# Two of eight top-layer x products moved to the tail, flag sums moved to VectorE, first two units paired

### Which function is being tuned?

```python
sr = enc(er_W1, ...)   # h = gelu(ln(x @ W1.T)); h @ W2.T -> (1024, 4, 512)
si = enc(ei_W1, ...)
...                    # attention, output projection -> attn_r, attn_i
R = einsum('bnd,ned->bne', attn_r, int_Wr) - einsum('bnd,ned->bne', attn_i, int_Wi)
I = einsum('bnd,ned->bne', attn_r, int_Wi) + einsum('bnd,ned->bne', attn_i, int_Wr)
phase = arctan2(Ii*Rj - Ri*Ij, Ri*Rj + Ii*Ij)        # per pair i, j of the four tokens
f = cos(phase) * strength[..., None]
sup_r = einsum('bijd,bjd->bd', f, R); sup_i = einsum('bijd,bjd->bd', f, I)
...                    # divided by their norm
mr = sup_r @ meas_Mr.T - sup_i @ meas_Mi.T
mi = sup_r @ meas_Mi.T + sup_i @ meas_Mr.T
z = gelu(ln(sqrt(mr**2 + mi**2) @ post_W.T + post_b))
h = relu(concat([z, r_x], 1) @ W_top1 + b_top1)       # r_x part: (1024, 2048) x (2048, 512)
h = relu(h @ W_top2 + b_top2)
y = h @ W_top3
```

### What was edited?

The batch tiles are blended in the order 0, 1, 4, 5, 6, 7, 2, 3. The first TX phase makes the x products of two of its four tiles only; the words of x of the other two (tiles 2 and 3) are stored to DRAM, and so are the words of W_top1 that the second TX phase makes. In the last two rounds of the blend loop these words come back (4 MB of x in place of the output projection's weights, 8 units of 1 MB per tile through the ring), and TensorE makes each tile's products in up to three groups. The sums of zero flags, made by GpSimd before, are made by VectorE. The first two units of the first G1 phase are loaded, split and multiplied quarter by quarter in turn. Renamed semaphores are left out of the diff.

```diff
+ORDER = (0, 1, 4, 5, 6, 7, 2, 3)
+LATE = 2
+LATE_UNITS = {NT - 2: (((0, 0), (0, 1), (1, 0)), ((1, 1), (2, 0), (2, 1), (3, 0), (3, 1)), ()),
+              NT - 1: (((0, 0), (3, 1)), ((0, 1), (1, 1), (1, 0), (2, 0)), ((3, 0), (2, 1)))}
+    _p["tiles"] = HT - LATE if _p.get("half") == 0 else HT
...
+        def store_words(sp, base, m):
+            for q in range(4):
+                sp.wait_ge(wl_ready, 4 * (base + m) + q + 1)
+                for z, words in enumerate((w_hi, w_lo)):
+                    sp.dma_start(dram["wtx_words"][m, z, :, q * QC:(q + 1) * QC], words[:, q, :].bitcast(F32))\
+                        .then_inc(tx_stored[q], 16)
...
         def first_quarter(sp, q):
-            sp.dma_start(w_raw[:, 0, q * QC:(q + 1) * QC], dram["w1r"][0, :, q * QC:(q + 1) * QC])\
-              .then_inc(quarter_loaded[q], 16)
+            for u in range(2):
+                sp.dma_start(w_raw[:, u, q * QC:(q + 1) * QC], dram["w1r"][u, :, q * QC:(q + 1) * QC])\
+                  .then_inc(quarter_loaded[q] if q < 3 else w_loaded[u], 16)
...
+                    if ph["kind"] == "TX" and ph["half"]:
+                        if i or e:
+                            store_words(sp, ph["unit"], 2 * i + e - 1)
+                        if (i, e) == (1, 1):
+                            store_words(sp, ph["unit"], 2 * i + e)
+                    elif ph["kind"] == "TX" and (i, e) == (1, 1):
+                        for t in range(LATE):
+                            for z, words in enumerate((x_hi, x_lo)):
+                                sp.dma_start(dram["late_x"][t, z].rearrange("p (k c) -> p k c", k=KT),
+                                             words[:, :, (HT - LATE + t) * P:(HT - LATE + t + 1) * P].bitcast(F32))\
+                                    .then_inc(late_x_stored, 16)
...
                     def hi(q):
+                        if ph["kind"] == "TX" and ph["half"]:
+                            act.wait_ge(tx_stored[q], 32 * (m + 1))
...
+                    if ph is PHASES[0] and first:
+                        if e == 0:
+                            for q in range(4):
+                                for unit in range(2):
+                                    slot = (2 * q + unit) % 4
+                                    pe.wait_ge(wl_ready, 2 * q + unit + 1)
...
-                        for j in (1, 2, 3, 0) if late_bank else range(4):
+                        for j in (1, 2, 3, 0) if late_bank else range(ph.get("tiles", 4) if ph["kind"] == "TX" else 4):
...
+                elif kind == "tx":
+                    sp.dma_start(ring_r[:, slot, :], dram["wtx_words"][a, b]).then_inc(ring_loaded[slot], 16)
...
+                if (i, kind, a, b) == (NT - 1, "int", 3, 1):
+                    sp.wait_ge(S["o_done"], 8 * NT)
+                    for t in range(LATE):
+                        for z in range(2):
+                            sp.dma_start(wo[t][z][:, :], dram["late_x"][t, z]).then_inc(late_x_loaded, 16)
...
-            for t in range(NT):
-                pool.wait_ge(S["mask_made"], t + 1)
-                for f, c, apart in PAIRS:
-                    pool.tensor_tensor(pair_zero[:, f:f + c, :], zero[:, 0:c, :],
-                                       zero[:, apart:apart + c, :], ALU.add).then_inc(S["pair_zero_made"], 1)
...
             def tail_x1(t):
-                dve.wait_ge(S["x1_loaded"], 16 * t + 16)
+                late = t - (NT - LATE)
+                if late < 0:
+                    dve.wait_ge(S["x1_loaded"], 16 * t + 16)
+                else:
+                    dve.wait_ge(S["tx_done"], 8 * late + 8)
+                    dve.wait_ge(S["h1_ready"], t)
...
-                dve.tensor_tensor(x1[:, :], x1[:, :], b_top1, ALU.add).then_inc(S["x1_biased"], 1)
+                dve.tensor_tensor(x1[:, :], x1[:, :] if late < 0 else bank[late][:, :], b_top1, ALU.add)\
+                   .then_inc(S["x1_biased"], 1)
...
             def zeros(t):
-                if t:
-                    dve.wait_ge(S["pair_zero_made"], 3 * t)
                 dve.wait_ge(S["n2_ready"], t + 1)
+                c.wait(c.k)
                 dve.tensor_scalar(zero[:, :, :].rearrange("p n d -> p (n d)"), t0, TINY, None,
                                   ALU.is_equal).then_inc(S["mask_made"], 1)
+                dve.wait_ge(S["mask_made"], t + 1)
+                for f, k, apart in PAIRS:
+                    c.step(dve.tensor_tensor(pair_zero[:, f:f + k, :], zero[:, 0:k, :], zero[:, apart:apart + k, :],
+                                             ALU.add))
...
+            def late_x(t, group):
+                late = t - (NT - LATE)
+                x = [wo[late][e][:, :].rearrange("p (k c) -> p k c", k=KT).bitcast(F32R) for e in range(2)]
+                for m, z in LATE_UNITS[t][group]:
+                    at = LATE_AT[(t, m, z)]
+                    w = unit(t + 2, "tx", m, z, True).rearrange("p (k c) -> p k c", k=4).bitcast(F32R)
+                    if at == 0 and late == 0:
+                        pe.wait_ge(late_x_loaded, 32 * LATE)
+                        pe.wait_ge(S["ri_ready"], N * NT - 1)
+                    for kt in range(4):
+                        for e in range(2 - z):
+                            mm = pe.matmul(bank[late][:, :], x[e][:, 4 * m + kt, :], w[:, kt, :],
+                                           start=at + kt + e == 0, stop=(at, kt, e) == (7, 3, 1 - z))
+                    mm.then_inc(S["tx_done"], 1)
```

More of the change, by code:

```diff
@@ L42 @@
 HT = HALF // P
+ORDER = (0, 1, 4, 5, 6, 7, 2, 3)
+LATE = 2
+LATE_UNITS = {NT - 2: (((0, 0), (0, 1), (1, 0)), ((1, 1), (2, 0), (2, 1), (3, 0), (3, 1)), ()),
+              NT - 1: (((0, 0), (3, 1)), ((0, 1), (1, 1), (1, 0), (2, 0)), ((3, 0), (2, 1)))}
+LATE_AT = {(t, *u): k for t, groups in LATE_UNITS.items() for k, u in enumerate(sum(groups, ()))}
 KT = IN // P
@@ L71 @@
     _unit += _p["units"]
-    _acc += HT if _p["kind"] == "TX" else KT
-    _store += {"G1": 0, "G2": KT, "TX": HT // 2}[_p["kind"]]
+    _p["tiles"] = HT - LATE if _p.get("half") == 0 else HT
+    _acc += _p["tiles"] if _p["kind"] == "TX" else KT
+    _store += {"G1": 0, "G2": KT, "TX": _p["tiles"] // 2}[_p["kind"]]
 UNITS = _unit
@@ L234, in encode @@
         xl_ready = sem("xl_ready")
+        late_x_stored = sem("late_x_stored")
+        tx_stored = [sem(f"tx_stored{q}") for q in range(4)]
         consts = sem("consts")
@@ L239, in encode @@
         s_hi_made = sem("s_hi_made")
[L240 to L243, removed]
+        split_loaded = [sem(f"split_loaded{i}") for i in range(2)]
+        split_stored = [sem(f"split_stored{i}") for i in range(2)]
         sum_loaded = [sem(f"sum_loaded{i}") for i in range(2)]
         sum_stored = [sem(f"sum_stored{i}") for i in range(2)]
-        pre_hi = sem("pre_hi")
-        pre_lo = sem("pre_lo")
         sum_made = sem("sum_made")
-        qkv_hi = sem("qkv_hi")
-        qkv_lo = sem("qkv_lo")
+        split_hi = sem("split_hi")
+        split_lo = sem("split_lo")
         dev_ready = sem("dev_ready")
@@ L379, in load @@
                     if ph is PHASES[0] and first:
+                        if e:
+                            sp.wait_ge(wl_ready, 7)
                         return
@@ L438, in scalar, with split_first, split_w @@
         def scalar(act):
[L439 to L443, removed]
+            def split_first(q):
+                for u in range(2):
+                    k = 2 * q + u
+                    if q < 3:
+                        act.wait_ge(quarter_loaded[q], 32)
+                    else:
+                        act.wait_ge(w_loaded[u], 16)
+                    if k >= 4:
+                        act.wait_ge(w_used, k - 3)
+                    act.copy(w_hi[:, k % 4, :], w_raw[:, u, q * QC:(q + 1) * QC]).then_inc(wh_ready, 1)
+            def split_w(slot, u_base, i, q):
+                if q == 0:
                     act.wait_ge(w_loaded[slot], 16 * i + 16 * (u_base // 2 + 1))
-                if not first_unit:
-                    act.wait_ge(w_used, 8 * i + (4 * u_base + q - 3))
+                act.wait_ge(w_used, 8 * i + (4 * u_base + q - 3))
                 act.copy(w_hi[:, q, :], w_raw[:, slot, q * QC:(q + 1) * QC]).then_inc(wh_ready, 1)
@@ L472, in scalar @@
                 if kt % 4 == 1:
-                    split_w(0, 0, 0, kt // 4, True)
+                    split_first(kt // 4)
             act.wait_ge(vecs_loaded, 16)
@@ L479, in step @@
                     u, m = ph["unit"] + e, 2 * i + e
-                    more = not (last and e == 1)
+                    more = not (last and e == 1) and not (ph is PHASES[0] and first and e == 0)
                     def hi(q):
+                        if ph["kind"] == "TX" and ph["half"]:
+                            act.wait_ge(tx_stored[q], 32 * (m + 1))
                         if more:
@@ L492, in step @@
                             for z in range(2):
-                                act.wait_ge(pre_stored[z], 16 * EARLY_JOBS // 2)
```

(74 more changed lines are left out.)

38 lines of the change are left out of this document (18 added, 20 removed).

### What does the profiler show before the change?

How to read it: one execution, slowest core, us unless ns; L and a number is a source line. 1 busy time by engine, 2 the same in 40 slices (tenths; PEclk the granted TensorE clock), 3 DMA queues, 4 the chain that set the end, 5 groups by cost and what they waited for, 6 DMA issues and landing times.

```text
span 2925.8 us, 33169 instructions
## 1 busy us (share of the span) xinstructions
PE 2840.5 (97%) x11792; PEld 2187.2 (75%) x11792; DVE 1822.7 (62%) x2615; ACT 1166.6 (40%) x1796; POOL 102.9 (4%) x65
## 2 busy tenths in 40 slices
PE   8999999999999999999999999999999999999975
PEld 7888887888888888887888888888875555666643
DVE  5554553355533655443435777877775888888985
ACT  4434443344323443244335555555552222333322
POOL 0000000000000000000021000000000101111110
PEclk9999999999999999999999999999999999999987
DMA  7932234532344223445883223223247788888872
GB/s 283 383 126 101 100 111 151 175 109 100 112 143 147 101 92 123 146 128 190 290 321 119 87 72 111 98 94 115 101 183 288 277 335 315 320 326 317 319 264 83
DMA packets 170983, 530.85 MB, mean 181 GB/s; under 512 B 12544, under 2 KB 78208, under 8 KB 123904
## 3 DMA queue, kind: packets, MB, share of 16 engines
q1 hardware_dynamic: 101120, 493.76, 46.8%
q10 hardware_dynamic: 68736, 35.66, 4.1%
q0 software_dynamic: 1024, 0.07, 0.0%
HBM read 431.92 MB, written 97.52 MB: 181 GB/s over the span
## 4 chain that ended last, share of the span: by engine, by line
PE 84%; DVE 6%; DMA 5%; ACT 3%; issue 1%; SPq 0%; ACTq 0%; DVEq 0%
PE bank L748 44%; PE bank L1728 11%; PE bank L1659 11%; PE bank L1675 5%; PE bank L1751 5%; PE bank L1688 4%; DMA w_raw<-w2r 2%; PE bank L1808 2%; ACT k_st L999 1%; DMA w_raw<-w1r 1%; PE bank L1702 1%; PE bank L1829 1%; DVE work L1281 1%; DVE w_lo L589 1%; PE bank L1630 1%
## 5 line engine op out<-in xcount | busy, mean ns | idle before, releaser
L589 DVE TENSOR_TENSOR w_lo<-w_raw,w_hi 128x512 fp32r<-128x512 f32 x544 | 370.1, 690 | 722.9 <-ACT w_hi L448 722.0
L448 ACT CAST w_hi<-w_raw 128x512 fp32r<-128x512 f32 x544 | 329.9, 617 | 435.4 <-PE bank L748 194.7
L748 PE MATMUL bank<-x_hi,w_hi 128*128 128x512 f32 x1024 | 400.4, 391 | 11.9 <-DVE w_lo L589 11.8
L748 PE MATMUL bank<-h_hi,w_hi 128*128 128x512 f32 x1024 | 403.3, 394 | 8.0 <-DVE w_lo L589 7.6
L748 PE MATMUL bank<-h_hi,w_lo 128*128 128x512 f32 x1024 | 399.9, 391 | 0.0
L748 PE MATMUL bank<-h_lo,w_hi 128*128 128x512 f32 x1024 | 399.9, 391 | 0.0
L748 PE MATMUL bank<-x_lo,w_hi 128*128 128x512 f32 x1024 | 399.6, 390 | 0.0
L748 PE MATMUL bank<-x_hi,w_lo 128*128 128x512 f32 x1024 | 399.4, 390 | 0.0
L1659 PE MATMUL bank<-s_in,w_qk 128*128 128x512 f32 x1536 | 368.1, 395 | 0.0
L1728 PE MATMUL bank<-ring_f,a_t 128*128 128x512 f32 x768 | 337.0, 593 | 0.5 <-DMA ring_f<-wsum 0.4
L1659 PEld LDWEIGHTS bank<-s_in,w_qk 128*128 128x128 f32 x1536 | 286.0, 188 | 57.9
(11 more groups left out here) (172 smaller groups left out, 3396.9 us busy)
## 6 DMA issues: line engine op xcount, KB each, us to landing
ring_f<-wf SPq DMA_DIRECT2D x80, 1024.0 KB, 7.0
ring_r<-wmeas SPq DMA_DIRECT2D x48, 1024.0 KB, 4.8
w_raw<-w1i SPq DMA_DIRECT2D x32, 1024.0 KB, 4.8
w_raw<-w2r SPq DMA_DIRECT2D x32, 1024.0 KB, 5.7
s<-stage ACTq DMA_DIRECT2D x128, 256.0 KB, 4.7
w_raw<-w2i SPq DMA_DIRECT2D x32, 1024.0 KB, 5.6
s_in<-s SPq DMA_DIRECT2D x32, 1024.0 KB, 7.6
o<-o_stage SPq DMA_DIRECT2D x64, 512.0 KB, 3.1
```

Source lines behind the costliest of these rows:

```text
L448: act.copy(w_hi[:, q, :], w_raw[:, slot, q * QC:(q + 1) * QC]).then_inc(wh_ready, 1)
L589: dve.tensor_tensor(w_lo[:, q, :], w_raw[:, slot, q * QC:(q + 1) * QC], w_hi[:, q, :], ALU.subtract).then_inc(wl_ready, 1)
L748: mm = pe.matmul(out, a_, b_, start=(kt == 0 and k == 0), stop=(kt == KT - 1 and k == 2))
```

### What were the times without the change?

| | us |
|---|---|
| median of three runs | 2929.66 (2927.46 to 2930.64) |
| profiled execution | 2927.63, span 2925.8 |
| PE busy | 2840.5 (97%) |
| PEld busy | 2187.2 (75%) |
| DVE busy | 1822.7 (62%) |
| ACT busy | 1166.6 (40%) |
| POOL busy | 102.9 (4%) |
| DMA moved | 530.85 MB, 181 GB/s over the span |

### What was expected?

TensorE, never idle around the first TX phase, was taken to set the end there, and VectorE the pace in the last two rounds. A 13 us gain less 2 lost in the tail gave -11, or 2919 us, range 2908 to 2930.

### Did it help?

The edit hardly moved the run time (-0.18%).

The changed kernel takes 2922.5 us (median of 15 runs, 2920.76 to 2925.37) against 2927.93 for the kernel before (15 runs): ratio 0.9982, interval 0.9974 to 0.9990. It is 5.4 us faster, half of the 11 us that were forecast, and just short of the 0.2% line. The time lies inside the range of 2908 to 2930.

The account below looks back on a forecast made before the run.

Parts of the forecast that it names:

- the 0.2% line: Whole kernel: faster by over 0.2% given chance 0.74, within 0.2% 0.18, slower 0.08.
- The products' worth: First TX phase: 96 matmuls leave TensorE's full stretch, 22.1 us; most are hidden in the last two rounds.
- The first TX phase: Around that phase: 22 us out, less an 8 us stall and 1 us for layer norm sums, leaves 13 us gained.
- The term for the stores: Next phase's first unit: 4 MB of x words queued ahead take 14 us and stall TensorE 8 us.
- The term for the norm: Behind the first TX phase: the layer norm's sums, which had a phase twice as long, cost 1 us.
- The tail: Last blend rounds: flag sums, extra loads and clock together give a net loss of 2 us.
- Tile 6's measure and post late by some 5 us: Tail: extra loads make tile 6's measure and post late by some 5 us, and VectorE waits in order.
- the unlikely case: Stores stall the next phase 14 us, ring loads hold back both tails 8 us each: 2937 us; slower had chance 0.08.
- The extra loads: Tail: an extra 20 MB take 56 us at q1's 360 GB/s, where the tail moved 258 and 80 GB/s.
- The clock: Tail: busier TensorE may keep the clock above 0.76 and give back 2 us.
- The sums of flags: Tail: without GpSimd's sums some 4 us of slowed VectorE work go; the three sums on VectorE cost 2 to 3.
- The start: Kernel start: gives about nothing; TensorE is busy 19.96 of 30 us, its first 8 us idle being the first loads.

### Why was the prediction half right?

**The main cause.** The change takes 96 products, 21.8 us at 0.227 us each, out of a stretch in which TensorE never stopped, and the kernel became 5.4 us faster, where 11 were forecast and over 0.2% was held the likeliest. The rest was given back to the transfers that carry the postponed work. With the sixteen loads of weight words for the moved products left out, and the products kept (on words already in SBUF), the kernel took 2911.9 us in place of 2922.5: 10.6 us. With the stores of x's words put behind the next phase's first two loads, it took 2915.18: 7.3 us. With both, 2902.51 us, 24.0 below the kernel before. That these 24.0 come near the 21.8 is chance. In that run's trace TensorE still waits 4.9 us for the layer norm and the second TX phase still costs some 4 us of the lead (how much earlier the same instruction starts than in the kernel before); the tail gains 7.8, from a lead of 17.5 to 25.3, partly in the stretch where GpSimd no longer slows VectorE (4.6) and partly in the last tile, whose post and first top products run at full clock (3.8).

**The products' worth, right.** Taken as 22 us and hidden in the tail. That the 96 products cost nothing there that shows is borne out by the run without their loads: the last tile's measure parts and amplitude transposes lie 5.4 us apart with 24 of the products in between, and 5.4 in the kernel before without them.

**The first TX phase, near in sum, one term wrong.** A net gain of 13 us was forecast: 22, less 8 for a load behind the 4 MB of stores and 1 for the layer norm's sums. The lead behind that phase was 11.6 us in the profiled execution and 9.0 to 9.8 in the traces of the four other runs that keep these stores ahead of the loads. The term for the stores was about right: with the stores put behind, the kernel gained 7.3 us and the lead was 17.9. The term for the norm was too small: of the 7.9 us that TensorE waited, 4.9 were for VectorE's chain for the layer norm, which had to end in a phase half as long, and they stayed with the stores put behind. Only 3.0 us were a wait for the load behind the stores (2.8 to 4.7 in the four other traces), with a stretch at 0.76 of the clock behind it. The two delays seem to overlap: TensorE, held up by the norm, comes later to the load. The Trainium skill ("DMA: Bandwidth & Descriptors", section "Two DMAs through the same engine are not ordered") states that descriptors within one queue of one DMA engine start in order; the trace agrees, in that the load issued at 210.19 us behind the stores reached ScalarE only at 220.07.

**The second TX phase, missed.** The prediction gave it no term. SyncE works in program order, and the issue of the next phase's first load stood behind the stores of the last unit's words; ScalarE waited 6.5 us for it and the lead fell from 12.1 to 10.0 us. With the load issued ahead of these stores TensorE's wait there fell from 8.1 to 5.0 us, the kernel took 2918.84 us, and the lead stayed: 12.5 ahead of the phase, 12.6 at the encoder's end.

**The tail, wrong in size.** A net loss of 2 us was forecast. In the profiled execution it was 5.3, from a lead of 8.7 to 3.4, and in the traces of three other runs that keep the tail's loads 3.3 to 4.0. Tiles 6 and 7 are the last two of the loop; their weights come through a ring of six slots.
- Tile 6's measure and post late by some 5 us: right. VectorE waited 1.9 and 3.75 us, and the lead fell from 13.3 to 8.3.
- Tile 7's round, for which nothing was counted in the sum (a loss in both tails stood only in the unlikely case): this is the step that failed there. Four of its units could be loaded only when the measure products gave their slots back, the first was issued at 2881.61 us, and the transposes of the amplitude, next in program order, came at 2900.09, some 6 us late: with these four loads alone left out they started at 2893.87, and the kernel took 2917.69 us, 4.8 less. The extra loads were summed over the whole tail and not followed slot by slot. In the trace both hold them back in turn: until 2875 us the DMA engines were mostly idle (0.27 busy from 2850 on) while SyncE waited for slots, and from 2880 to 2900 they were busy without a gap at 422 to 424 GB/s.
- The clock: 2 us forecast, 1.7 found in the profiled execution. Post and the first top product of the last tile ran at full clock (3.7 us each in place of 5.4), but the second top product fell to half clock (3.7 us in place of 2.0). In five of six traces of variants that one took 2.0 us as well, so there the clock gives 3.4.
- The sums of flags: a gain of 1 to 2 us was forecast. The work on VectorE did fall by about 2.8 us (4.7 of slowed work against 1.9 of sums), but with the sums back on GpSimd the kernel took 2922.14 us, the same: VectorE then waits less for the products whose words are loaded. With all these loads left out and the stores put behind, the lead grew from 17.5 to 22.2 us over that work and was still 21.6 at tile 7's amplitude, so there the gain is kept in the trace; no run without the loads has the sums on GpSimd.

**The start, right.** Nothing was expected of the paired first units, and at 189 us the two kernels stand 0.1 us apart.

What is left open: whether a larger ring, which would let the loads start earlier in the idle stretch, wins the 10.6 us back. From 2800 to 2850 the DMA engines were busy all the time at 417 GB/s, so for tile 6 more slots alone may not help. A larger ring was not tried.

### What carries over to other kernels?

Work moved from a full stretch into an idle one is paid in its operands: count the loads it needs there by slot and by issue order, round by round, and not as a total over the stretch. A store put into an in-order queue delays every load that is issued behind it, both while it is transferred and while its issuing engine waits for data to store; put it behind the next loads that are needed. Halving a phase also shortens the time in which its side chains can hide; here a layer norm's statistics, hidden before, cost 4.9 us of waits.

### What did the runs show of the hardware?

- The issue of a store itself can hold its engine: the first 1 MB store in 512-byte pieces took SyncE 0.60 us to issue, the next three 5.03, 3.38 and 3.18; with the stores put behind the loads it was 0.60, 5.08, 4.00 and 3.80.
- GpSimd's sums slowed VectorE's 2048-wide product from 2.28 to 4.23 us, and a 512-wide one from 0.69 to 2.51; with the sums put back on GpSimd they took 4.22 and 2.51. The Trainium skill ("GPSIMD Engine Reference", section "1. Specifications") states that GpSimd shares its SBUF interfaces with VectorE, with contention for instructions that have two SBUF inputs; both of these have two, and the trace agrees.
- The three bf16 sums, 3072 elements wide in all, took 1.90 us on VectorE; an f32 sum of 1536 took 1.76.
- In the last tile of the changed kernel TensorE ran at half clock from 2894 to 2898 us, products of 0.63 us and not 0.39, behind three waits for words of 0.8, 1.3 and 0.4 us among its products; with the words already in SBUF it did the same products without a wait and at 0.39.
